# Three last states transposed one by one, the low part of batch 1's input built by an adding DMA, and weight loads spread over more steps

### What does this kernel compute?

```python
xn = layernorm(x)                                   # (2, 512, 256)
# scan branch
x_dbl = xn @ W_xproj.T                              # 64 for delta, 16 for B, 16 for C
delta = softplus(x_dbl[..., :64] @ W_dt.T + b_dt)
dA, BX = exp(delta[..., None] * A), delta[..., None] * Bmat[:, :, None, :] * xn[..., None]
h[t] = dA[t] * h[t-1] + BX[t]                       # per batch, channel, state n
y[t] = sum_n h[t, :, n] * C[t, n] + D * xn[t]
# expert branch
C = top2(softmax(xn @ Wr))
moe = sum_e C[:, e] * (silu(xn @ Wg[e]) * (xn @ Wu[e])) @ Wd[e]      # hidden 176 each
shared = sigmoid(xn @ Wsg) * ((silu(xn @ Sg) * (xn @ Su)) @ Sd)      # hidden 704
out = x + y + moe + shared
```

### Which lines change?

1. States 29, 30 and 31 are transposed directly; before, 30 and 31. The adding DMA of state 29 goes, the chains now end with states 27 and 28 (before 28 and 29), and the transposes of state 30 stand in step 33 before `down(32)`.
2. For batch 1, `xl` is set to minus `xnT`, rounded to the type of `xl`, by ACT in step 4; then a DMA that POOL issues in step 5 adds `xnT` to it. Before, DVE subtracted `xh` from the transposed input in step 5. `project_x(1)` no longer waits for `xl`, and `up` of batch 1 waits for the DMA.
3. Chunk m of the weights, from 7 on, is loaded no sooner than 5 steps before its first use: for chunks 7 to 13 in steps 9, 11, ..., 21 (before 8, 9, ..., 14), for 14 to 16 in steps 23, 25, 26 (before 16, 18, 20).

```diff
@@ -52,8 +52,9 @@
 
 
 CHAIN = 8
-LINKS = [s for s in range(S - 2) if s % CHAIN > 1]
-ENDS = [s for s in range(S - 2) if s % CHAIN >= CHAIN - 2 or s >= S - 4]
+DIRECT = S - 3
+LINKS = [s for s in range(DIRECT) if s % CHAIN > 1]
+ENDS = [s for s in LINKS if s % CHAIN >= CHAIN - 2 or s + 2 >= DIRECT]
 HS = 6
 
 SKIP = (1, N + 1)
@@ -175,6 +176,8 @@
         xnT_act = sem("xnT_act")
         xh_ready = sem("xh_ready")
         xl_ready = sem("xl_ready")
+        xl_set = sem("xl_set")
+        xl_in = sem("xl_in")
         proj_ps = sem("proj_ps")
         proj_ready = sem("proj_ready")
         sm_ps = sem("sm_ps")
@@ -330,7 +333,7 @@
                 if 0 <= s < S - 3:
                     load_b(s + 3)
                 for m in range(WS, CHUNKS):
-                    if last_k(m - WS) + 1 == k:
+                    if max(last_k(m - WS) + 1, first_k(m) - 5) == k:
                         load_w(m)
                 if k == 8:
                     save_rows(1)
@@ -391,6 +394,12 @@
                     pool.wait_ge(skip_in, 16 * (SKIP.index(s - 2) + 1))
                 pool.dma_start(hc[:, s % HS, :, :], hc[:, (s - 2) % HS, :, :], accum_op=ALU.add)\
                     .then_inc(summed[s % 2], 16)
+
+            def add_x():
+                pool.wait_ge(xl_set, 1)
+                pool.wait_ge(xnT_act, NB)
+                pool.dma_start(xl[:, :, tokens(1)].bitcast(F32), xnT[:, :, tokens(1)], accum_op=ALU.add)\
+                    .then_inc(xl_in, 16)
 
             def add_delta():
                 pool.wait_ge(soft_ready, KC + 1)
@@ -426,6 +435,8 @@
                 for m in range(3, CHUNKS):
                     if (m == k + 2 if m < WS else k == first_k(m) - 2):
                         low_w(m)
+                if k == 5:
+                    add_x()
                 if k == 10:
                     add_delta()
                 if k == 13:
@@ -460,6 +471,9 @@
                     act.wait_ge(xnT_dve, 1)
                 act.wait_ge(xnT_act, b + 1)
                 act.activation(xh[:, :, tokens(b)], xnT[:, :, tokens(b)], ACT.Copy).then_inc(xh_ready, 1)
+
+            def negate_x():
+                act.activation(xl[:, :, tokens(1)], xnT[:, :, tokens(1)], ACT.Copy, scale=-1.0).then_inc(xl_set, 1)
 
             def high_w(m):
                 s, n = m % WS, columns(m)
@@ -595,6 +609,7 @@
                 if k == 4:
                     turned_x(1)
                     high_x(1)
+                    negate_x()
                 if k == 5:
                     copy_proj()
                 if k == 6:
@@ -652,9 +667,9 @@
                 dve.wait_ge(xnT_ps, 1)
                 dve.tensor_copy(xnT[:, 0, tokens(0)], ps[:, TURNED[0], :]).then_inc(xnT_dve, 1)
 
-            def low_x(b, kc):
-                dve.wait_ge(xh_ready, b + 1)
-                dve.tensor_tensor(xl[half(b, kc)], ps[:, TURNED[b] + kc, :], xh[half(b, kc)].bitcast(F32),
+            def low_x(kc):
+                dve.wait_ge(xh_ready, 1)
+                dve.tensor_tensor(xl[half(0, kc)], ps[:, TURNED[0] + kc, :], xh[half(0, kc)].bitcast(F32),
                                   ALU.subtract).then_inc(xl_ready, 1)
 
             def copy_proj():
@@ -756,7 +771,7 @@
             def finish(b):
                 dve.wait_ge(chain_done, sum(s < N * (b + 1) for s in ENDS))
                 if b:
-                    dve.wait_ge(y_done, 2)
+                    dve.wait_ge(y_done, S - DIRECT)
                 last = max(k for k in range(NF) if FFN[k][1] == b)
                 for k in range(2):
                     if last == NF - 1 and k == 0:
@@ -776,9 +791,9 @@
             turned_x()
             link(measure(6, 8, 2))
             moments(1)
-            low_x(0, 0)
+            low_x(0)
             copy_proj()
-            low_x(0, 1)
+            low_x(1)
             roots(1)
             logits(0)
             choose(0)
@@ -793,9 +808,6 @@
                         scan(k - LEAD, kc)
                     for kc in range(KC):
                         weigh_h(k - LEAD, kc)
-                if k == 5:
-                    for kc in range(KC):
-                        low_x(1, kc)
                 weigh_up(k)
                 silu(k)
                 if k == 6:
@@ -825,7 +837,6 @@
 
             def project_x(b):
                 if b:
-                    pe.wait_ge(xl_ready, KC * NB)
                     pe.wait_ge(xnT_act, NB)
                 for kc in range(KC):
                     if b == 0:
@@ -865,7 +876,10 @@
 
             def up(k):
                 m, b = FFN[k]
-                pe.wait_ge(xl_ready, KC * (b + 1))
+                if b:
+                    pe.wait_ge(xl_in, 16)
+                else:
+                    pe.wait_ge(xl_ready, KC)
                 pe.wait_ge(wl_ready, m + 1)
                 if k in (2, 3):
                     pe.wait_ge(q_ready, k - 1)
@@ -965,10 +979,12 @@
                 if k == 7:
                     turn_gates(1)
                     full_rank(1, 0)
+                if k == NF - 1:
+                    turn_y(S - 2)
                 down(k - 1)
                 if k - 2 - LEAD in ENDS:
                     turn_chain(k - 2 - LEAD)
-                if S - 2 <= k - LEAD < S:
+                if k - LEAD in (DIRECT, S - 1):
                     turn_y(k - LEAD)
                 if k == 5:
                     project_x(1)
```

### Where does the old version spend its time?

One profiled execution on the slowest core, in us unless ns is written; L12 is line 12 of the kernel. 1 busy time (PEld: TensorE's weight loads), 2 busy tenths in 40 slices (PEclk: granted clock), 3 DMA queues, 4 the chain that ended last, 5 costly groups with the idle time before them and its releaser, 6 DMA issues.

```text
span 194.1 us, 2704 instructions
## 1 busy us (share of the span) xinstructions
PE 182.9 (94%) x818; PEld 140.8 (73%) x818; DVE 178.5 (92%) x272; ACT 93.9 (48%) x155; POOL 156.1 (80%) x113
## 2 busy tenths in 40 slices
PE   7889999999999999998899999999998999996993
PEld 2337788867868788876677788877876888775881
DVE  1899999999989999899989999999999998999982
ACT  2499995562476674343432723444434244342310
POOL 1055899999669997699999999889999989799400
PEclk9999999999999999999999999999999999999999
DMA  6925943898838999999999989889998726697006
GB/s 165 346 103 128 386 152 108 197 212 199 195 104 167 266 248 217 329 290 291 286 263 242 259 232 207 123 266 286 233 227 174 212 110 179 144 227 142 16 14 204
DMA packets 18489, 39.53 MB, mean 204 GB/s; under 512 B 2217, under 2 KB 4586, under 8 KB 18474
## 3 DMA queue, kind: packets, MB, share of 16 engines
q1 hardware_dynamic: 14202, 25.73, 41.5%
q0 software_dynamic: 3728, 13.11, 35.5%
q10 hardware_dynamic: 544, 0.52, 0.8%
HBM read 24.80 MB, written 1.18 MB: 134 GB/s over the span
## 4 chain that ended last, share of the span: by engine, by line
PE 39%; DVE 17%; POOL 16%; DMA 11%; issue 9%; SPq 5%; ACT 1%; DVEq 0%; POOLq 0%
PE ps L862 19%; PE ps L908 11%; DVE ps L703 7%; DMA hc<-hc 6%; POOL bx L370 6%; POOL hid L384 4%; PE ps L916 4%; DMA bb<-rows 3%; POOL hc L392 3%; DVE hc L714 2%; DVE qs L730 2%; PE ps L843 2%; PE ps L833 2%; POOL wg_l L351 2%; DMA xt<-x 2%
## 5 line engine op out<-in xcount | busy, mean ns | idle before, releaser
L370 POOL TENSOR_TENSOR bx<-u,bb 128x1024 f32<-128x1024 f32 x31 | 81.5, 2629 | 2.0 <-issue 2.0
L703 DVE TENSOR_TENSOR_SCAN ps<-ps,bx 128x512 f32<-128x512 f32 x64 | 74.8, 1214 | 1.5 <-POOL bx L370 1.5
L908 PE MATMUL ps<-w_r,hid 128*128 128x256 f32 (+1 forms) x272 | 64.8, 381 | 1.2 <-POOL hid L384 1.2
L862 PE MATMUL ps<-xh,wg_h 128*128 128x512 f32 x132 | 56.4, 428 | 3.7 <-DVE qs L730 2.0
L908 PEld LDWEIGHTS ps<-w_r,hid 128*128 128x128 f32 (+1 forms) x272 | 50.8, 189 | 11.5 <-issue 3.8
L548 ACT ACTIVATE th<-ps 128x512 f32<-128x512 f32 (+1 forms) x34 | 20.3, 597 | 75.2 <-PE ps L862 75.2
L862 PE MATMUL ps<-xl,wg_h 128*128 128x512 f32 x132 | 52.1, 395 | 0.0
L862 PE MATMUL ps<-xh,wg_l 128*128 128x512 f32 x132 | 52.1, 395 | 0.0
L538 ACT ACTIVATE ps<-delta,A 128x512 f32<-128x512 f32 x64 | 41.7, 684 | 7.5 <-DVE hc L714 7.5
L384 POOL TENSOR_TENSOR hid<-ag,qs 128x512 f32<-128x512 f32 (+1 forms) x26 | 37.0, 1423 | 5.8 <-DVE ag L741 5.0
L714 DVE TENSOR_TENSOR hc<-ps,cc 128x512 f32<-128x512 f32 x64 | 40.6, 675 | 0.0
(11 more groups left out here) (77 smaller groups left out, 94.0 us busy)
## 6 DMA issues: line engine op xcount, KB each, us to landing
hc<-hc POOLq DMA_DIRECT2D x22, 512.0 KB, 6.9
bb<-rows SPq DMA_DIRECT2D x32, 256.0 KB, 4.9
cc<-rows SPq DMA_DIRECT2D x32, 256.0 KB, 4.7
w_r<-w SPq DMA_DIRECT2D x17, 384.0 KB, 5.7
hc<-soft POOLq DMA_DIRECT2D x2, 512.0 KB, 6.1
out<-xt SPq DMA_DIRECT2D x3, 256.0 KB, 2.2
xt<-x SPq DMA_DIRECT2D x1, 512.0 KB, 5.5
delta<-soft POOLq DMA_DIRECT2D x1, 512.0 KB, 6.6
```

The source lines that it names most:

```text
L370: pool.tensor_tensor(bx[:, s % 2, :, :], u[:, :, tokens(b)], bs[:, None, :].to_broadcast([P, KC, L]), ALU.mult).then_inc(bx_ready, KC)
L703: dve.tensor_tensor_scan(ps[:, DA + kc, :], ps[:, DA + kc, :], bx[:, s % 2, kc, :], 0.0, ALU.mult, ALU.add).then_inc(scanned, 1)
L862: last = pe.matmul(ps[:, bank, :], gate_up(wt, m, part * KC + kc), xs[:, kc, tokens(b)], start=kc == 0 and k == 0, stop=kc == KC - 1 and k ...
L908: last = pe.matmul(acc(b)[:, j, :], units(hid, k)[:, j * P:(j + 1) * P], w_r[0:rows_used, m % WS, 2 * KC * P:], start=first and j % 2 == 0 ...
```

### How fast was the old version?

| what | value |
|---|---|
| median of 3 runs | 196.26 us |
| time of the profiled execution | 195.88 us |
| its span | 194.1 us |
| granted TensorE clock, mean | 0.999 |
| PE busy | 182.9 us (94%) |
| DVE busy | 178.5 us (92%) |
| POOL busy | 156.1 us (80%) |
| ACT busy | 93.9 us (48%) |
| adding DMA hc<-hc, 512 KB, median from issue to landing | 6.9 us |
| adding DMA delta<-soft, 512 KB, from issue to landing | 6.6 us |
| weights w_r<-w, 384 KB, median from issue to landing | 5.7 us |
| DMA share and rate, 62 to 82 us | 1.02, 255 GB/s |
| DMA share and rate, 82 to 107 us | 1.02, 276 GB/s |
| DMA share and rate, 107 to 125 us | 0.88, 211 GB/s |

### What happened to the run time?

Faster: a run takes 0.83% less time than it did.

| | before | after |
|---|---|---|
| median of 9 runs each | 196.29 us (195.43 to 196.89) | 194.93 us (194.26 to 195.27) |
| ratio, 95% interval | | 0.9917 (0.9894 to 0.9939) |
| profiled execution, its span | 195.88 us, 194.1 us | 194.36 us, 192.4 us |

The kernel is 1.36 us faster by the medians, 0.7%; the ratio, estimated with an interval of its own, puts it at 0.8%. The spans of the nine executions of after lie between 192.3 and 192.5 us.

A forecast was written before the change was run, and what follows sets the result against it. PE and DVE were taken as nearly level through the middle, each part gaining only what it takes from the engine ending a stretch, with PE closed at the end. 0.7 + 0.5 - 0.2 = 1.0 us less gave 195.3 us, range 194.1 to 196.8 us.

The forecast's parts named there:

- the stated range: Whole kernel: likeliest time 195.3 us, between 194.1 and 196.8 us; chance 0.46 for faster by over 0.5%.
- The step that failed: Between 61 and 97 us, DMA engines full: a weight load every second step lets POOL's late bb row land in time.
- the first term: Spread loads, 61 to 97 us: gain 0.7 us of DVE's 0.95 us wait for POOL at 97.57 us.
- The end: PE closed from 177.07 us: up(32) about 0.4 us late, 0.98 us back before up(33); 0.5 us less in sum.
- so up(32) starts about 0.4 us late: Before 177.07 us: two sets of 8 transposes, 1.97 us, stand where PE had 1.54 us free.
- The other half: In front of up(33): one set of transposes stands instead of two, which gives back 0.98 us.
- The third term: Adding DMA for xl: 1.28 us off DVE counts 0; landing at about 49.5 us, just before up(7), costs 0.2 us.
- PE's closed chain: PE's products, closed from 45.10 us to up(7) at 50.02 us, end that stretch; DVE would only wait longer.

### Why was the prediction mostly right, and where its steps were off?

The forecast was 195.3 us, 1.0 us less, from three terms: 0.7 us for the spread loads, 0.5 us for the new order at the end, and 0.2 us lost to the DMA that builds the low part. Measured: 194.93 us, 1.36 us less. That the number came so near is in part luck: all three terms were too low for what the traces show (about 1.0, 0.9 and +0.2 us gained), and 0.8 us of it was lost between span and device time, for a reason that stays open. With the 1.8 us between the two that the kernel before has, the median span of 192.3 us would have given about 194.1 us, the lower edge of the stated range.

- **The main cause of the gain is the order in the sync engine's queue.** Before, the load of chunk 7 stood in front of the store of batch 1's rows and waited until 61.76 us for the product that frees its buffer; that of chunk 8 stood at 66.30 us in front of four small copies. So the broadcast row that POOL's product for state 11 of the scan needs was issued at 73.38 us and landed 5.8 us later; POOL stood 2.00 us for it until 79.33 us, never caught up, and let DVE wait 0.95 us before the scan at 97.57 us. With the loads spread alone the kernel took 195.0 us against 196.5 us, and the wait was gone. With one load per step as before, but each a step later, so that as many bytes per step go out but the store and the small copies no longer stand behind a long wait, it took 194.9 us against 196.5 us; the row was issued at 67.96 us. With only the first two loads put back early it took 195.8 us against 196.2 us, with 2.13 us of POOL and 1.00 us of DVE back in the trace.
- **The step that failed is the reason for the first term.** "With a weight load in every second step the row should land in time" put the loss down to bytes, because the DMA engines were full from 61 to 97 us. The place, the late row and the chain from POOL to DVE were right. But the rate of loads hardly mattered here; what mattered was that a load which must wait did not stand ahead of transfers that need not. The DMA share between 62 and 82 us went only from 1.02 to 1.00. The Trainium skill, "DMA: Bandwidth & Descriptors", section "Anatomy of one DMA — SWDGE (gpsimd) path", says that DMA engines do not wait on semaphores and that any such wait happens on the issuing sequencer before dispatch. The trace agrees: between 56.10 and 61.76 us the sync engine's queue issued nothing, and the store of the rows went out 0.37 us after the load that had waited.
- **Its size was too low.** 0.7 us was counted, of a wait of 0.95 us. The two traces give 1.02 us between the scans of states 13 and 14, and the medians with the loads alone changed 1.5 us (by the ratio 0.8 to 1.7 us). A likely reason for the difference is that the profiled execution of before was one of its faster ones: 194.1 us of span, with a median of 194.7 us over 21 executions. That the wait is longer in the slower ones is not shown.
- **The end was forecast at 0.5 us and brought 0.9 us in the trace.** The step "so up(32) starts about 0.4 us late" was wrong: the 16 transposes were priced at 1.97 us, the length of their group in the timeline, against 1.54 us of free time. From the start of the `down` before them to that of up(32) there are 3.50 us in both traces; in after the `down` takes 1.80 us of these and the transposes 1.70 us, start to start, and up(32) starts where the silu lets it. In the timeline the groups overlap by about 0.2 us on each side. "Perfetto Trace Analysis" of the Trainium skill, section "Tensor Engine Instruction (MATMUL, LD_WEIGHTS)", says that the end of such a row is computed and not observed; the overlap in this trace agrees with that. The other half, one set of transposes less in front of up(33), held: with the ends of the chains changed alone the last `down` starts 0.92 us sooner, 0.06 us of which the scans have; forecast 0.98 us.
- **The third term had the wrong sign.** The adding DMA for the low part of batch 1's input was forecast to give nothing and to cost 0.2 us; in the trace it gave 0.24 us. It landed 6.8 us after its issue, forecast 6.6 to 6.9 us, and the first products of batch 1 waited 0.23 us for it, but the scans lost nothing by that. DVE, relieved of 1.28 us, only waits longer for the tanh (0.76 us, before 0.27 us), as forecast. What was overlooked stands just ahead of PE's closed chain that starts at 45.10 us: at 43.13 us PE's projection of batch 1 waited 0.38 us for that very subtraction on DVE. Without it PE goes from one `down` to the next `up` in 3.12 instead of 3.35 us, and the scans move up by 0.24 us between states 3 and 5, in both traces that have this part and in none of the five others. Alone it took 195.93 us against 196.5 us, ratio 0.998 (0.9963 to 0.9997); there most of the lead is lost again at the late row for state 11.
- **The parts do not add up in the metric.** Alone they take off 1.5, 1.0 and 0.6 us by the medians, together 1.36 us. In the trace of after they do add up: 1.02 us at the late row, 0.24 us at PE's projection and 0.87 us at the end, less 0.19 us by which this execution began later, are 1.94 of the 1.97 us by which the last `down` starts sooner. In the metric part of the rest can be named: the median span of after is 192.3 us against 194.7 us and 194.4 us in the two sets of before, but between span and device time after has 1.96 to 2.97 us, median 2.59 us, where before has 1.76 to 1.86 us in 40 executions. So 0.8 us of what the trace gained does not arrive in the metric.

### What carries over to other kernels?

Where one queue issues transfers of several kinds, look for one that waits for a buffer ahead of others that wait for nothing; moving the load one step later, to where its buffer is just free, was worth as much as halving the rate. When an engine only waits for another (DVE here for PE), the length of the work taken from it is not gained: 1.28 us less of DVE gave 0.24 us, and that because PE had waited for its result. So look for who waits for the work before it is priced at nothing. When an engine has a gap of 1.5 us, price what you put in from start to start along the chain of waits, not by the group's length in a timeline. And take more than one execution's span before a profiled wait is priced: this one was one of the short ones.

### What did the runs show of the hardware?

- With loads that wait ahead of other transfers in the queue the time scatters more: the spans of before go over 1.5 us (193.9 to 195.4 us in 21 executions), those with the loads spread over 0.3 us (193.1 to 193.4 us in five, and 192.3 to 192.5 us in the nine of after). Loads one step later give 193.0 to 193.1 us and once 193.8 us. What differs from one execution to the next is not shown.
- The same row of 256 KB took 5.3 to 8.1 us from issue to landing, and the mean rate of the stretch from 62 to 82 us does not tell how long: 5.7 us at 228 GB/s (first two loads early), 7.2 us at 249 GB/s (loads spread alone), 5.3 us at 250 GB/s (chain ends alone), 5.8 us at 255 GB/s (before), 8.1 us at 272 GB/s (loads one step later).
- With the changed ends of the chains the device time is 1.95 to 3.10 us above the span, in all 19 executions of the two kernels that have them; in all 80 others of these runs, those of before among them, it is 1.75 to 1.86 us. Eight more products in PE's program at the start do not do it. What does stays open.
- The granted clock of after is 1.00 up to 190 us, 0.66 from 190 to 191 us and 0.50 from 191 to 192 us, the lower of its two levels (1.2 of 2.4 GHz). PE had no work from 188.8 us on, and only the last store was awaited, so this costs nothing.
